# New orders of the mixer step on four engines, with the input's transposes and the ranks' products between the two halves of the mixtures

## The edit

TensorE: `mix_kv` is cut into its halves h; the input's transposes and then the ranks' products (`rank_rows`) stand between them. `rank_rows` stood ahead of `route` and now comes behind it. VectorE: normalising the next rows moves ahead of `split_o`, `k_map` moves behind the second `own_heads`, the router's operations are reordered, and it takes the split of wd from GpSimd. ScalarE: the square root moves up, the repeat of xn's last 64 columns comes here from GpSimd, the transposed input is copied ahead of the scalings, and x2t and the attended rows are copied after five scalings, in the other order.

```diff
 GpSimd
             def step_a(s):
-                if batches(s, 1):
-                    repeat_last(xn, xn_ok, xn_twice, s, 1)
                 if batches(s, 0):
                     scale_v(s, 0)
-                if parts(s, 0) and s.slot(0, U) != 2:
+                if parts(s, 0) and s.slot(0, U) < 2:
                     split_low(pool, pool_passed, s, 0)
...
 VectorE
-                for k, stage in ((-3, moments2), (-3, invert2), (-3, normalise2), (-5, store_gap),
-                                 (1, statistics), (-2, split_o),
-                                 (1, moments), (0, q_map), (1, invert), (-4, add_bias), (-5, add_region), (1, normalise),
-                                 (-4, largest), (-5, own_ranks), (-1, lambda s, k: own_heads(s, k, 0)), (-4, experts),
-                                 (-5, sum_places), (0, k_map), (-1, lambda s, k: own_heads(s, k, 1)),
-                                 (1, split_x_low), (-4, one_hot),
+                for k, stage in ((-3, moments2), (1, statistics), (1, moments), (-3, invert2), (-3, normalise2), (-5, store_gap),
+                                 (0, q_map), (1, invert), (1, normalise), (-2, split_o), (-4, add_bias),
+                                 (-4, largest), (-1, lambda s, k: own_heads(s, k, 0)), (-5, add_region), (-4, experts),
+                                 (-5, own_ranks), (-5, sum_places), (-1, lambda s, k: own_heads(s, k, 1)),
+                                 (1, split_x_low), (0, k_map), (-4, one_hot),
                                  (-2, residual), (-2, statistics2)):
...
-                    if stage is residual and parts(s, 0) and s.slot(0, U) == 2:
+                    if stage is residual and parts(s, 0) and s.slot(0, U) >= 2:
                         split_low(dve, dve_passed, s, 0)
...
 ScalarE
+            def spread1(s, k):
+                reach(act, mv_ok, s.n(k + 1))
+                reach(act, rstd_ok, s.n(k))
+                act.activation(std1[:, :], mv[:, s.slot(k, 2), :, 1], ACT.Sqrt, scale=1.0 + EPS_LN, bias=eps[:, 0:1]).then_inc(std_ok, 1)
+            def copy_attended(s, k):
+                reach(act, orow_ok, s.n(k + 1))
+                reach(act, xt_ps_ok, at_most(s.n(k + 2 + 1), BATCH))
+                attended = orow_ps.rearrange("p (j c) -> p j c", j=J)
+                act.activation(o_rows[:, :, 0:C], attended, ACT.Copy)
+                act.activation(o_rows[:, :, C:CX], attended[:, :, P:C], ACT.Copy).then_inc(orow_copied, 1)
+            def copy_x2t(s, k):
+                reach(act, x2_ps_ok, s.n(k + 1))
+                reach(act, xl_ok, at_most(s.n(k + 4 + 1), BATCH))
+                act.activation(x2t[:, 0, :], xt_ps[:, 0, :], ACT.Copy)
+                act.activation(x2t[0:CB, 1, :], xt_ps[0:CB, 1, :], ACT.Copy).then_inc(x2t_ok, 1)
...
             def step_a(s):
...
+                if batches(s, 1):
+                    spread1(s, 1)
                 if batches(s, 0):
...
                         ins = act.activation(vs[:, j, :], kv_ps[j][:, C:2 * C], ACT.Copy)
                     ins.then_inc(v_ok, 1)
-                if batches(s, 1):
-                    reach(act, mv_ok, s.n(1 + 1))
-                    reach(act, rstd_ok, s.n(1))
-                    act.activation(std1[:, :], mv[:, s.slot(1, 2), :, 1], ACT.Sqrt, scale=1.0 + EPS_LN, bias=eps[:, 0:1]).then_inc(std_ok, 1)
...
+                if batches(s, 1):
+                    reach(act, xn_ok, s.n(1 + 1))
+                    act.activation(xn[:, :, C:CX], xn[:, :, P:C], ACT.Copy).then_inc(xn_twice, 1)
+                    copy_xt(s, 1)
+                    split_x_high(s, 1)
                 if batches(s, 0):
                     reach(act, v_ok, s.n(0 + 1))
                     reach(act, mix_ok[1], s.n(0))
...
-                    scale_v(s, VX_POOL, VX_POOL + 1)
-                if batches(s, 1):
-                    copy_xt(s, 1)
-                    split_x_high(s, 1)
+                    scale_v(s, VX_POOL, VX_POOL + 5)
+                if batches(s, -3):
+                    copy_x2t(s, -3)
+                if batches(s, -1):
+                    copy_attended(s, -1)
                 if batches(s, 0):
-                    scale_v(s, VX_POOL + 1, PIECES - 3)
...
-                    scale_v(s, PIECES - 3, PIECES - 2)
+                    scale_v(s, VX_POOL + 5, VX_POOL + 7)
                 if batches(s, -2):
...
                 if batches(s, 0):
-                    scale_v(s, PIECES - 2, PIECES)
+                    scale_v(s, VX_POOL + 7, PIECES)
...
 TensorE
-            def mix_kv(s, k):
+            def mix_kv(s, k, h):
                 reach(pe, k_ok, s.n(k + 1))
-                for h in range(2):
-                    reach(pe, kvbd_ok[h], s.n(k))
+                reach(pe, kvbd_ok[h], s.n(k))
                 reach(pe, vx_pool, s.n(k + 1))
                 reach(pe, vx_act, s.n(k + 1))
...
             def route(s, k):
                 reach(pe, x2t_ok, s.n(k + 1))
+                reach(pe, rank_ok, s.n(k - 1))
...
             def rank_rows(s, k):
...
-                reach(pe, logit_ok, at_most(s.n(k + 1), BATCH))
+                reach(pe, logit_ok, at_most(s.n(k + 1 + 1), BATCH))
...
-                for k, stage in ((0, project_kv), (-2, transpose_o), (0, project_q), (-5, rank_rows), (-4, route),
-                                 (-1, mix_kv), (1, transpose_x), (-1, lambda s, k: apply_q(s, k, 0)),
+                for k, stage in ((0, project_kv), (-2, transpose_o), (0, project_q), (-4, route),
+                                 (-1, lambda s, k: mix_kv(s, k, 0)), (1, transpose_x), (-5, rank_rows), (-1, lambda s, k: mix_kv(s, k, 1)),
+                                 (-1, lambda s, k: apply_q(s, k, 0)),
                                  (-2, project_out), (-3, transpose_x2), (-1, lambda s, k: apply_q(s, k, 1))):
```

More of the change, by code:

```diff
@@ L589, in scale_v @@
                 ins.then_inc(vx_pool, 1)
-            def repeat_last(rows, ready, done, s, k):
-                reach_alone(pool, pool_passed, (ready, s.n(k + 1)))
-                copy_on(pool, rows[:, :, C:CX], rows[:, :, P:C]).then_inc(done, 1)
             def step_a(s):
-                if batches(s, 1):
-                    repeat_last(xn, xn_ok, xn_twice, s, 1)
                 if batches(s, 0):
                     scale_v(s, 0)
-                if parts(s, 0) and s.slot(0, U) != 2:
+                if parts(s, 0) and s.slot(0, U) < 2:
                     split_low(pool, pool_passed, s, 0)
@@ L1019, in step_a @@
                         act.wait_ge(dve_made, DVE_CONSTANTS)
-                    scale_v(s, VX_POOL, VX_POOL + 1)
-                if batches(s, 1):
-                    copy_xt(s, 1)
-                    split_x_high(s, 1)
-                if batches(s, 0):
-                    scale_v(s, VX_POOL + 1, PIECES - 3)
[L1026 to L1037, removed]
-                    scale_v(s, PIECES - 3, PIECES - 2)
+                    scale_v(s, VX_POOL, VX_POOL + 5)
[3 more added lines that the diff above has]
+                    copy_attended(s, -1)
+                if batches(s, 0):
+                    scale_v(s, VX_POOL + 5, VX_POOL + 7)
                 if batches(s, -2):
@@ L1106, in project_q @@
                 ins.then_inc(q_ps_ok, 1)
-            def mix_kv(s, k):
+            def mix_kv(s, k, h):
                 reach(pe, k_ok, s.n(k + 1))
-                for h in range(2):
-                    reach(pe, kvbd_ok[h], s.n(k))
+                reach(pe, kvbd_ok[h], s.n(k))
                 reach(pe, vx_pool, s.n(k + 1))
                 reach(pe, vx_act, s.n(k + 1))
[L1115 to L1121, removed]
+                for j in range(J):
+                    for g in range(HALF // PAIR):
+                        c = slice(h * HALF + g * PAIR, h * HALF + (g + 1) * PAIR)
+                        ins = pe.matmul(mix_ps[h][g * PAIR:(g + 1) * PAIR, :], ks[:, j, c], vx[:, j, :, c],
+                                        start=j == 0, stop=j == J - 1, tile_position=(0, g * PAIR))
+                ins.then_inc(mix_ok[h], 1)
             def project_out(s, k):
```

## The program it belongs to

```python
xn = layernorm(x); q, k, v = split((xn * gamma + beta) @ w_qkv)   # 12 heads of 16
q = relu(q) + 1e-6; k = relu(k) + 1e-6
kv  = einsum('bhnwd,bhnwe->bhnde', k, v)        # for each piece
kv  = einsum('ij,bhjde->bhide', w_piece, kv)    # pieces mixed
out = einsum('bhnwd,bhnde->bhnwe', q, kv)
x   = x + out @ w_out + b_out
t   = layernorm(x)
logits = t @ W_router + expert_bias; top2 = top_k(logits, 2)
out = x + shared_expert(t) + sum over top2 of softmax weight * expert(t)
```

## The kernel as it stood

| what | value |
|---|---|
| median of 3 runs | 1168.02 us (1167.89 to 1169.62) |
| the profiled execution | 1169.01 us, its span 1167.2 us |
| TensorE busy in the span | 1049.5 us (90%) |
| VectorE busy | 833.6 us (71%) |
| ScalarE busy | 573.8 us (49%) |
| GpSimd busy | 611.3 us (52%) |

### Its profile

One profiled execution on the slowest core, in us unless ns is written; L12 is line 12 of the kernel. 1 busy time (PEld: TensorE's weight loads), 2 busy tenths in 40 slices (PEclk: granted clock), 3 DMA queues, 4 the chain that ended last, 5 costly groups with the idle time before them and its releaser, 6 DMA issues.

```text
span 1167.2 us, 31379 instructions
## 1 busy us (share of the span) xinstructions
PE 1049.5 (90%) x8681; PEld 911.0 (78%) x8682; DVE 833.6 (71%) x2261; ACT 573.8 (49%) x1378; POOL 611.3 (52%) x904
## 2 busy tenths in 40 slices
PE   2999999999999985399999999999999999999997
PEld 2666665666666653399999999899999999999997
DVE  4688788888888778255555555555555568888888
ACT  2777776777767763133333333333333333433332
POOL 3358888888888876455555555555555530000000
PEclk9999999999999996699999999999999999999999
DMA  2442222222322222122222222222222225555554
GB/s 56 134 134 73 80 84 71 66 72 79 88 63 73 76 68 74 39 65 69 65 67 68 67 68 67 68 67 68 63 67 68 67 67 172 168 166 165 163 166 126
DMA packets 144165, 102.85 MB, mean 88 GB/s; under 512 B 62226, under 2 KB 137300, under 8 KB 144084
## 3 DMA queue, kind: packets, MB, share of 16 engines
q1 hardware_dynamic: 126932, 69.56, 22.0%
q0 software_dynamic: 17152, 32.27, 9.0%
HBM read 62.11 MB, written 39.65 MB: 87 GB/s over the span
## 4 chain that ended last, share of the span: by engine, by line
PE 55%; issue 3%; DMA 1%; DVE 0%; POOL 0%; ACT 0%; SPq 0%; POOLq 0%; DVEq 0%
PE bank L1076 31%; PE bank L1244 15%; PE bank L1255 6%; PE bank L1222 4%; DMA y_rows<-vx,tile_dest 1%; DMA vx<-xn_rows,tile_ids 0%; DMA vx<-xn_rows 0%; POOL table L578 0%; DVE ol L911 0%; ACT oh L1055 0%; DVE vx L936 0%; DVE vx L951 0%; DVE vx L924 0%; DVE vx L946 0%; DVE xl L915 0%
## 5 line engine op out<-in xcount | busy, mean ns | idle before, releaser
L1055 ACT ACTIVATE oh<-bank 128x384 fp32r<-128x384 f32 x200 | 98.2, 491 | 320.0 <-PE bank L1255 318.3
L626 POOL DMA_INDIRECT y_rows<-vx,tile_dest x136 | 133.7, 983 | 169.1 <-DMA y_rows<-vx,tile_dest 108.5
L978 ACT ACTIVATE vx<-vs,piece 128x384 f32<-128x384 f32 x320 | 175.0, 606 | 76.1 <-PE bank L1119 76.1
L931 DVE TENSOR_TENSOR vx<-vx,bank 128x384 f32<-128x384 f32 x200 | 110.8, 554 | 139.4 <-ACT vx L1064 119.2
L1244 PE MATMUL bank<-wd,oh 128*128 (+1 forms) x600 | 175.7, 347 | 2.4 <-DVE ol L911 2.3
L1076 PE MATMUL bank<-wa_h,xh 128*128 (+1 forms) x400 | 153.8, 384 | 26.0 <-issue 26.0
L578 POOL DMA_INDIRECT table<-ids,place x128 | 127.1, 993 | 56.3 <-issue 31.1
L619 POOL DMA_INDIRECT vx<-xn_rows,tile_ids x133 | 128.0, 963 | 48.2 <-issue 38.1
L1064 ACT ACTIVATE vx<-bank 128x384 f32<-128x384 f32 x200 | 98.3, 492 | 99.7 <-PE bank L1076 99.7
L911 DVE TENSOR_TENSOR ol<-bank,oh 128x384 fp32r<-128x384 f32 x200 | 111.5, 557 | 42.7 <-ACT oh L1055 40.0
L946 DVE TENSOR_REDUCE vx<-bank 128x192 f32<-128x384 f32 x200 | 111.4, 557 | 38.7 <-PE bank L1244 38.7
(11 more groups left out here) (192 smaller groups left out, 2275.1 us busy)
## 6 DMA issues: line engine op xcount, KB each, us to landing
vx<-y_rows SPq DMA_DIRECT2D x64, 192.0 KB, 2.5
vx<-xn_rows SPq DMA_DIRECT2D x64, 128.0 KB, 2.2
xin<-in_x_dram SPq DMA_DIRECT2D x32, 192.0 KB, 2.5
res_rows<-res SPq DMA_DIRECT2D x32, 192.0 KB, 2.7
xn_rows<-xn SPq DMA_DIRECT2D x32, 192.0 KB
xin<-res_rows SPq DMA_DIRECT2D x64, 96.0 KB, 2.1
out_dram<-vx SPq DMA_DIRECT2D x64, 96.0 KB, 1.7
table<-fill SPq DMA_DIRECT2D x5, 832.0 KB, 5.0
```

Of the source, the lines that this page charges most:

```text
L626: pool.indirect_dma_start(y_rows, bass.IndirectOffsetOnAxis(ap=tile_dest[:, slot:slot + 1], axis=0), yo[:, slot, :], None).then_inc(y_put[ ...
L978: ins = act.activation(vx[:, :, i, :], vs[:, :, :], ACT.Copy, scale=piece[:, i:i + 1])
```

## A guess before measuring

It took the mixer stage as bound by GpSimd and TensorE, both close to full: of 0.9 us idle a step 0.4 is given back, so 0.5 x 33 steps = 16 us less, 1152 us, range 1142 to 1165.

## On the chip

Change in run time: +1.0%.

The changed kernel takes 1181.36 us (median of 5 runs, 1176.31 to 1183.45) against 1168.84 us before in the same comparison (5 runs, 1167.89 to 1169.62): a ratio of 1.0102, with a 95% interval of 1.0082 to 1.0122. I had predicted 1152 us, between 1142 and 1165.

What follows compares the result with a forecast made beforehand.

Steps and rivals of the forecast that it cites:

- The wait for x2t's copy goes, 0.7 us a step: Mixer stage: x2t's copy now precedes the last five scalings and the attended rows' copy, so TensorE's 0.7 us wait before transposing goes.
- GpSimd is freed of the repeat and of wd's split, from 12.85 us a step to 12.2: Mixer stage: GpSimd loses the repeat (0.32 us) and wd's split (1.44 us every fourth step), 51.4 to 48.7 us in four steps.
- VectorE's work fits, and 0.4 us a step is given back: VectorE must finish wd's split (0.7 us), normalise and split_o before mid-mixtures, k_map moves later; 0.4 of 0.9 us given back.
- ScalarE repeats xn in 255 ns: Mixer stage: the repeat of xn's last columns, moved to ScalarE, takes 255 ns by the same shape, done before the mixtures' middle.
- TensorE without its waits needs 12.1 us a step: Mixer stage: without its waits for x2t's copy and GpSimd's repeat, TensorE needs 12.1 us of the 13.1 us step.
- The way to the other side, 1178 us by stalls between the halves of over 1 us a step: Mixtures: TensorE stalls over 1 us a step on VectorE and ScalarE, 0.3 us a step lost, 1178 us; slower given 0.11.

## Review

### Why the prediction was wrong

**The main cause.** The change put the input's transposes between the halves of the mixtures, and so made TensorE wait there for the repeat of xn's last columns: 31.9 us in 26 waits from 60 to 440 us, against 7.3 us in 13 before. That is more than the 20.2 us of waits for x2t's copy that it took away: all of TensorE's waits in this stretch went from 28.8 to 38.0 us, and the kernel from 1168.84 to 1181.36. The repeat is late because of where the change put it and what leads to it. Three things hold it or the step up, and each was taken away:

- VectorE's statistics of the next rows wait for the transfer of x, 40.4 us in 27 waits, where before no such wait is seen. The load can start only when the residual has freed the buffer, and in the step looked at it released VectorE 3.0 us after it was issued. With a fifth buffer for x, added to the two moves named next, the kernel fell from 1164.66 to 1138.71 us; added to the changed kernel alone it gained nothing (1182.39 us).
- On ScalarE the repeat stands behind the split of the expert weights, which waits for a transfer of its own, 14.2 us in 7 waits, against 1.8 us in 3 before. With the split moved behind the repeat alone the kernel took 1167.96 us, 13.4 us less than the changed kernel.
- VectorE's subtraction for xl, the low part of the transposed input, runs beside GpSimd's six scalings. They slow each other: a scaling went from 686 to 799 ns, and where GpSimd came late, xl lasted 4.13 us in the changed kernel and up to 4.8 us in its variants, and not 0.68. With xl made ahead of the second kvbd product (the mixed matrices times `own_head`), alone, the kernel took 1169.39 us, and the scalings were at 687 ns. This move also filled VectorE's own waits for the second half of the mixtures (10.4 us in 11 waits before the move, 1.2 in 2 after it), and no run separates the two effects. With xl left in its place and one of the six scalings given to ScalarE, in the kernel with five buffers and the late split, the ratio to the kernel before the change fell from 0.9990 to 0.9854.

Each of the last two moves alone takes back about all of the 12.5 us that the change lost (13.4 and 12.0), both together give 16.7 us, all three 42.7 us. These are differences of medians from separate comparisons, in which the kernel before the change had medians of 1167.48 to 1169.20 us, so each is good to about 2 us. So they are not separate sums: they feed one chain, and how much one of them costs depends on the others. The placement of the transposes is not enough by itself to make the kernel slow: in the kernel of 1138.71 us they stand between the halves, and TensorE is busy 98.8 us of 100. No run put them back.

Part of the loss comes through TensorE's clock. From 60 to 420 us it was at 0.50 for 14 us after the change and not at all before. A step in which it fell took 4.62 us where the one before it took 3.13, so four such steps cost some 6 us, by my estimate. The four falls came behind TensorE's waits of 1.8 us or more, so I count them as a consequence of the waits; no run took the one away without the other.

**The wait for x2t's copy goes, 0.7 us a step: right.** It was 20.2 us in 29 waits, and the changed kernel has none.

**GpSimd is freed of the repeat and of wd's split, from 12.85 us a step to 12.2: wrong, and a step that failed.** I took away the durations and left the rest of its list as it was. The 21.8 us were removed, but its scalings gained 22.4 us. Six of them take 3.4 us undisturbed; beside VectorE's xl and its splits of wb and wd they took 4.0 to 5.6 us in most steps of the changed kernel, against 3.4 to 4.4 before. The total fell by 4.1 us instead of 22. Nor was the whole 12.85 us work: GpSimd was busy 82 us of 100, and 24.7 us from 60 to 440 us went before the issue of its scatters and 21.3 behind its conversion of the places. It is not what lost the time, as its own wait for the mixtures ahead of the scalings grew from 12.8 to 42.2 us.

**VectorE's work fits, and 0.4 us a step is given back: wrong, and the larger failure.** I summed VectorE's instructions as a list with no waits. The statistics had stood behind VectorE's wait for ScalarE's root (49.3 us in 29 waits, 1.7 us each), in which x could land. Moved ahead of the second normalising, they met the transfer, about 1.5 us a step (40.4 us in 27 waits). The trace of before would have shown the wait, though not its size: x was issued behind the residual at 208.60 and takes 2.5 us to land, against statistics that started at 212.47 and after the change would start at 210.5, so some 0.6 us a step by that estimate. The work itself was sized well: the split of wd takes 0.74 us on VectorE, and I had 0.7. Moving k_map behind the second kvbd product, which I had counted as a cost, made TensorE wait once, 3.4 us, from 60 to 440 us.

**ScalarE repeats xn in 255 ns: right in size (0.29 us), wrong in place.** I costed the instruction and did not look at what stands ahead of it in ScalarE's list, a split that waits for a transfer. Before, GpSimd made the repeat, and ScalarE reached its splits so late that it waited for their transfers only 1.8 us in all, and not 14.2.

**TensorE without its waits needs 12.1 us a step: right.** With five buffers, the late split and xl first most steps last 12.0 to 12.6 us.

**The way to the other side, 1178 us by stalls between the halves of over 1 us a step: that is what came.** The waits there are 1.2 us each on average (31.9 us in 26), a step went from 13.15 to 13.5 us, and the time was 1181.36 us. I had given it 0.11. What I lacked for a better chance was a count of the transfers in the chain to the repeat; the profile had two, and I had looked at engines alone.

### What to carry to other kernels

When an operation is moved up in an engine's list, look for the transfer that fed it: the old place may have hidden the whole landing. When a waiting instruction is moved into the middle of TensorE's work, follow its chain back through every list it crosses, and ask in each list what waits ahead of it. Where VectorE has an operation with two operands in SBUF and GpSimd a row of its own, their order within the step is a cost like any other: one swap was worth 12 us alone and, with two waits removed, some 28 us (the ratio to the kernel before went from 0.9990 to 0.9754). And where an edit wins nothing alone, that is no proof that its wait is harmless: the fifth buffer gave 0 us on the changed kernel and 26 us on the kernel with the late split and xl first.

### What the runs showed of the hardware

- Where the subtraction for xl (two operands in SBUF, 0.68 us alone) began 0.1 to 1.0 us behind the start of GpSimd's scalings, it lasted 1.6 to 4.81 us in 30 of 33 cases over all traces. In 26 of the 30 the scalings ran back to back at their shortest (six in 3.4 us), and xl ended about 0.5 us after the last of them or, where GpSimd had a split of weights right behind them, 0.5 us after that. Where it began 1.2 to 1.6 us behind, in 148 cases, xl took 0.68 to 0.75 us, and it was the scalings that were stretched, to as much as 5.6 us. In the kernel before it began 2.1 to 2.7 us behind and took up to 1.42 us. The kvbd product, which has one operand in PSUM, lasted 1.73 to 1.76 us throughout. The Trainium skill, page "SBUF — State Buffer", section "Who interferes with whom", says that a VectorE instruction with two SBUF inputs contends with a GpSimd instruction that reads SBUF, and calls the contention an exclusive lock. By that rule, the trace agrees as to the operands. The same section has the lock held for the whole instruction; here xl sat through up to six scalings and the split behind them. Why the start decides it no run here settles.
- TensorE's granted clock fell to 0.50 for between 3 and 4 us four times between 110 and 405 us in the changed kernel, and not once from 40 to 435 us before. The first fall came 1.5 us after TensorE had resumed (at 114.49 us) from a wait of 1.82 us; a wait of 2.42 us that ended at 213.02 us had no fall behind it. The kernels with more of TensorE's long waits behind xl had more of it from 60 to 420 us: 31 us at 0.50 with five buffers alone, 46 with the late split as well, and 3 with xl first besides. What these falls cost was not measured alone. The Trainium skill, "TensorE: Matmul & The Clock Gate", section "What's actually happening", puts the two levels at 1.2 and 2.4 GHz, set by how busy TensorE has been recently. The trace agrees: the only levels it shows over whole stretches are 0.50 and 1.00.
- With the waits for x and for the weights gone and the long subtractions left, four executions of one kernel lay 26 us apart, and with xl first, 2.6 us. The longest of the four had 12 long subtractions and its clock at 0.50 for 46 us. That the scatter comes from such meetings of two engines is likely but not shown, as the other three were not traced.
